# Experts' scatters that add into the output, full lists, a number row in PSUM, and a threshold search of three bits a round

### Which function is being tuned?

```
probs = softmax(x @ gate_w.T + gate_b);  topw, topi = top_k(probs, 2)
w_te  = weight of expert e for token t where e is one of the two, else -1
sel_w, sel_idx = top_k(w_te.T, cap)          # cap = int(1.2 * 8192 / 8) = 1228
h   = gelu(x[sel_idx] @ w1[e] + b1[e])       # 128 -> 512
out = (h @ w2[e] + b2[e]) * max(sel_w, 0)    # 512 -> 128
result = x_in + zeros.at[sel_idx].add(out)   # a token gets 0, 1 or 2 experts' rows
```

### Which lines change?

- The recurrence stage no longer zeroes `expert_out`, which is gone. SyncE stores each finished block of x2 straight to `out`.
- The experts' scatters go to `out` and add (`compute_op=ALU.add`). The final stage is gone. At each expert's first scatter GpSimd waits until all scatters of the expert before have landed, and at the first of all until x2 is in `out`.
- Each list is filled up to 1280 places with tokens that the expert doesn't take, whose weight in `wsel` = weight x taken is zero. `valid`, `spare`, `ycol` and `scat` are gone, `indices` has two steps, and the gather's row numbers serve the scatter too. Five more 128x512 operations in the rank stage give the untaken tokens their positions. The rows have 128 + 8 columns; the weights are stored in the rank stage, and GpSimd's first gather waits for this.
- The one-hots compare `list_lo` with a float32 row of numbers in PSUM bank 1, copied there at the stage's start. The transposes of even and odd blocks share bank 0, and `turn(n)` waits for `evac(n - 1)`. At the start `hidden(0)` stands ahead of `turn(1)`.
- The search takes three bits a round, ten rounds, unrolled. Of a round's seven values VectorE counts three, as before; ScalarE takes the other four as sums of signs, `Sign(value - weight)`. Two selections and a maximum replace the comparison and the predicated copies. A last step tries the threshold's next float.

The core of the diff (constants, buffers and the final stage's removed lines cut):

```diff
                 def factors(dve):
                     link = Chain(dve, s_rr)
-                    link(nc.vector.memset(zero[:], 0.0))
...
-                        sp.wait_ge(s_rr, 1)
-                        for n in range(ZC):
-                            sp.dma_start(y_dram[n * ZW:(n + 1) * ZW, :].rearrange("(p r) w -> p (r w)", p=P),
-                                         zero[:]).then_inc(s_yz, 16)
-                        sp.wait_ge(s_yz, ZC * 16)
+                        for i in range(NBLK):
+                            sp.wait_ge(s_rr, 3 + i + 1)
+                            sp.dma_start(out_rows[i * BLK:(i + 1) * BLK, :].rearrange("(t p) d -> p t d", p=P),
+                                         x2[:, i * BLK:(i + 1) * BLK].rearrange("p (t d) -> p t d", t=4)).then_inc(s_out, 16)
...
-                        link(nc.vector.tensor_copy(wdest[:, :, 0, :], wt[:]))
-                        link(nc.vector.scalar_tensor_tensor(out=wdest[:, :, 1, :], in0=oh2[:], scalar=float(T),
-                                                            in1=per_tile(C("token")), op0=ALU.mult, op1=ALU.add))
-                        nc.vector.tensor_copy(iota_b[:], C("iota")).then_inc(s_sc, 1)
+                        dve.sem_inc(s_sc, 1)
...
+                        for i in range(ROUNDS):
+                            link(nc.vector.tensor_tensor(cand[:], taken[:, 0:1].bitcast(I32).broadcast_to((P, CANDS)),
+                                                         bits[:, i * CANDS:(i + 1) * CANDS], ALU.bitwise_or))
+                            for c in range(DC):
+                                ins = nc.vector.tensor_scalar(above[:, c, :], weights, candf[:, c:c + 1], None,
+                                                              ALU.is_ge, ALU.add, accum_out=count[:, c:c + 1])
+                            link(ins)
+                            dve.wait_ge(s_thr, i + 1)
+                            nc.vector.scalar_tensor_tensor(out=taken[:, 1:1 + DC], in0=ps[:, 1, 0:DC], scalar=float(CAP),
+                                                           in1=candf[:, 0:DC], op0=ALU.is_ge, op1=ALU.mult)
+                            link(nc.vector.scalar_tensor_tensor(out=taken[:, 1 + DC:], in0=ps[:, 1, DC:CANDS],
+                                                                scalar=float(T - 2 * CAP), in1=candf[:, DC:],
+                                                                op0=ALU.is_le, op1=ALU.mult))
+                            link(nc.vector.tensor_reduce(taken[:, 0:1], taken[:], AX.X, ALU.max))
...
+                        for i in range(ROUNDS):
+                            act.wait_ge(s_t, 4 * i + 3)
+                            for c in range(AC):
+                                nc.scalar.activation(below[:, c, :], weights, ACT.Sign, scale=-1.0,
+                                                     bias=cand[:, DC + c:DC + c + 1].bitcast(F32),
+                                                     accum_out=signs[:, c:c + 1]).then_inc(s_ca, 1)
...
+                            nc.tensor.matmul(ps[:, 1, 0:DC], C("same_expert"), count[:], start=True, stop=True)
+                            pe.wait_ge(s_ca, AC * (i + 1))
+                            nc.tensor.matmul(ps[:, 1, DC:CANDS], C("same_expert"), signs[:], start=True, stop=True)\
+                                .then_inc(s_thr, 1)
...
+                        nc.vector.tensor_tensor(wsel[:], wt[:], sel[:], ALU.mult).then_inc(s_w8, 1)
                         dve.wait_ge(s_q, 3)
                         ranks()
+                        link(nc.vector.tensor_tensor(room[:], incl[:, NT - 1, :], ps[:, 2, (NT - 1) * E:NT * E], ALU.add))
+                        link(nc.vector.scalar_tensor_tensor(out=aa[:], in0=rank[:], scalar=-2.0, in1=per_tile(C("token")),
+                                                            op0=ALU.mult, op1=ALU.add))
+                        link(nc.vector.tensor_tensor(aa[:], aa[:], per_expert(room[:]), ALU.add))
+                        link(nc.vector.tensor_tensor(bb[:], aa[:], sel[:], ALU.mult))
+                        link(nc.vector.tensor_tensor(aa[:], aa[:], bb[:], ALU.subtract))
+                        link(nc.vector.tensor_tensor(rank[:], rank[:], aa[:], ALU.add))
...
-                        link(nc.vector.scalar_tensor_tensor(out=lo[:], in0=lo[:], scalar=1.0, in1=sel[:],
-                                                            op0=ALU.add, op1=ALU.mult))
-                        link(nc.vector.tensor_scalar(lo[:], lo[:], -1.0, None, ALU.add))
-                        link(nc.vector.tensor_scalar(one_up[:], C("partition"), 1.0, None, ALU.add))
+                    @block.sync
+                    def _(sp):
+                        sp.wait_ge(s_w8, 1)
+                        sp.dma_start(rows_dram.rearrange("(t p) w -> p t w", p=P)[:, :, P:XW], wsel[:]).then_inc(s_row, 16)
...
+                                if n == 0:
+                                    pool.wait_ge(s_row, 16)
...
                                 pool.wait_ge(s_ys, m + 1)
+                                if m == 0:
+                                    pool.wait_ge(s_out, 16 * NBLK)
+                                elif m % NB2 == 0:
+                                    for u in range(NBUF):
+                                        pool.wait_ge(s_sc[u], 32 * (m // NB2))
                                 for t in range(2):
+                                    x = m % NB2 * 2 + t
                                     nc.gpsimd.indirect_dma_start(
-                                        out=y_dram, in_=yw[:, m % NBUF, t, :], in_offset=None,
-                                        out_offset=bass.IndirectOffsetOnAxis(ap=scat[:, m % NBUF, t:t + 1], axis=0),
+                                        out=out_rows, in_=yw[:, m % NBUF, t, :], in_offset=None,
+                                        out_offset=bass.IndirectOffsetOnAxis(ap=gather_i[:, m // NB2, x:x + 1], axis=0),
+                                        compute_op=ALU.add,
...
-                            nc.vector.tensor_tensor(one_hot[:, n % NO, :, :], iota_b[:].unsqueeze(1).broadcast_to((P, CH, P)),
+                            nc.vector.tensor_tensor(one_hot[:, n % NO, :, :], ps[:, 1, 0:P].unsqueeze(1).broadcast_to((P, CH, P)),
...
+                        nc.vector.tensor_copy(ps[:, 1, 0:P], C("iota")).then_inc(s_it, 1)
+                        dve.wait_ge(s_it, 1)
                         payload(0)
...
                         collect(1, 1)
+                        hidden(0)
                         turn(1)
-                        hidden(0)
```

More of the change, by code:

```diff
@@ L1343, in routing @@
                 n1 = psb("n1", [P, NT])
-                wdest = psb("wdest", [P, NT, 2, E])
-                thr, cand = psb("thr", [P, 1], I32), psb("cand", [P, CANDS], I32)
-                take = psb("take", [P, CANDS], I32)
-                count = psb("count", [P, CANDS])
-                above = psb("above", [P, CANDS, TE], BF16)
+                cand = psb("cand", [P, CANDS], I32)
+                thr = psb("thr", [P, 1])
+                taken = psb("taken", [P, 1 + CANDS])
+                count, signs = psb("count", [P, DC]), psb("signs", [P, AC])
+                above, below = psb("above", [P, DC, TE], BF16), psb("below", [P, AC, TE], BF16)
                 thr8, room = psb("thr8", [P, E]), psb("room", [P, E])
                 pos_i = psb("pos_i", [P, NT, E], I32)
-                s_w, s_z, s_xh, s_tp, s_lt, s_lg, s_lo, s_c, s_row = (
-                    psem(n) for n in ("weights", "zero", "normed", "turned", "lt", "logits", "logits_out", "chain",
-                                      "rows_stored"))
+                s_w, s_z, s_xh, s_tp, s_lt, s_lg, s_lo, s_c = (
+                    psem(n) for n in ("weights", "zero", "normed", "turned", "lt", "logits", "logits_out", "chain"))
                 NB = 4
@@ L1501, in _ @@
                         link = Chain(dve, s_t)
+                        candf = cand[:].bitcast(F32)
                         link(nc.vector.tensor_copy(weights, ps[:, 0, :]))
[L1503 to L1509 removed]
+                        link(nc.vector.memset(taken[:, 0:1], 0.0))
+                        for i in range(ROUNDS):
[3 more added lines that the diff above has]
+                                ins = nc.vector.tensor_scalar(above[:, c, :], weights, candf[:, c:c + 1], None,
                                                               ALU.is_ge, ALU.add, accum_out=count[:, c:c + 1])
@@ new lines, in _ @@
+                        link(nc.vector.tensor_scalar(above[:, 0, :], weights, candf[:, 0:1], None,
+                                                     ALU.is_ge, ALU.add, accum_out=count[:, 0:1]))
+                        dve.wait_ge(s_thr, ROUNDS + 1)
+                        link(nc.vector.scalar_tensor_tensor(out=taken[:, 1:2], in0=ps[:, 1, 0:1], scalar=float(CAP),
+                                                            in1=candf[:, 0:1], op0=ALU.is_ge, op1=ALU.mult))
```

(25 more changed lines are left out.)

123 lines of the change are left out of this document (33 added, 90 removed).

### What did one profiled run look like?

One profiled execution on the slowest core, in us unless ns is written; L12 is line 12 of the kernel. 1 busy time (PEld: TensorE's weight loads), 2 busy tenths in 40 slices (PEclk: granted clock), 3 DMA queues, 4 the chain that ended last, 5 costly groups with the idle time before them and its releaser, 6 DMA issues. The chain is left out here.

```text
span 1856.6 us, 28343 instructions
## 1 busy us (share of the span) xinstructions
PE 1220.7 (66%) x10289; PEld 890.3 (48%) x10289; DVE 1170.9 (63%) x2653; ACT 638.6 (34%) x942; POOL 384.6 (21%) x380
## 2 busy tenths in 40 slices
PE   4489456868678695867768478986565124867750
PEld 2257344645555463655546245763345113757650
DVE  1343465877867777787778544438976667666524
ACT  2234333444535344454535224433421001322220
POOL 6640000000000000000000008303300004788750
PEclk9789756878878787888879778997765555998995
DMA  4210000000000000000000000004012002222329
GB/s 68 35 23 0 6 1 1 2 1 1 1 2 2 1 1 1 2 1 1 1 1 1 1 1 12 0 0 184 0 36 61 6 0 55 57 66 56 70 44 270
DMA packets 61045, 49.91 MB, mean 27 GB/s; under 512 B 15872, under 2 KB 54784, under 8 KB 59904
## 3 DMA queue, kind: packets, MB, share of 16 engines
q0 software_dynamic: 7168, 15.35, 5.1%
q1 hardware_dynamic: 45440, 28.77, 5.0%
q10 hardware_dynamic: 8320, 4.19, 0.8%
HBM read 25.75 MB, written 22.54 MB: 26 GB/s over the span
## 5 line engine op out<-in xcount | busy, mean ns | idle before, releaser
L1115 POOL CAST at_cp<-at_cn 128x128 f32<-128x128 bf16 x64 | 16.9, 300 | 926.9 <-DVE at_cn L650 732.4
L657 DVE TENSOR_TENSOR at_ee<-ps,at_ee 128x1024 f32<-128x1024 f32 x128 | 150.9, 1220 | 63.9 <-PE ps L856 61.7
L1013 ACT ACTIVATE at_ee<-ps 128x2048 f32<-128x2048 f32 x64 | 120.2, 1877 | 71.5 <-PE ps L809 71.1
L1664 POOL DMA_INDIRECT ex_xg<-expert_rows,gather_i x80 | 94.8, 1185 | 213.4 <-DVE gather_i L1714 189.4
L1852 ACT ACTIVATE ex_ht<-ps,ex_bs 128x256 f32<-128x256 f32 x160 | 66.9, 471 | 192.3 <-PE ps L1803 188.1
L387 PE MATMUL ps<-f_lt,f_w 128*128 128x512 f32 x256 | 127.1, 643 | 7.5 <-ACT f_lt L427 7.5
L433 ACT ACTIVATE f_ht<-ps,b1c 128x512 f32<-128x512 f32 x128 | 88.0, 687 | 122.4 <-PE ps L387 122.4
L856 PE MATMUL ps<-at_wm,at_ctm 32*128 32x256 f32 x1024 | 107.8, 427 | 30.4 <-DVE at_wm L670 17.2
L396 PE MATMUL ps<-f_w,f_ht 128*128 128x128 f32 x1024 | 118.9, 275 | 0.0
L396 PEld LDWEIGHTS ps<-f_w,f_ht 128*128 128x128 f32 x1024 | 116.9, 192 | 1.9 <-issue 1.9
L809 PE MATMUL ps<-at_qf,at_kf 32*128 32x256 f32 x1024 | 86.5, 456 | 41.5 <-ACT at_ee L1013 26.1
(11 more groups left out here) (249 smaller groups left out, 2540.1 us busy)
## 6 DMA issues: line engine op xcount, KB each, us to landing
expert_out<-re_zero SPq DMA_DIRECT2D x8, 1024.0 KB, 10.7
fin_y<-expert_out SPq DMA_DIRECT2D x16, 512.0 KB, 6.3
expert_rows<-ro_xh SPq DMA_DIRECT2D x16, 256.0 KB, 2.3
ex_we<-in_ew_dram SPq DMA_DIRECT2D x16, 256.0 KB, 4.0
out_dram<-x ACTq DMA_DIRECT2D x8, 512.0 KB, 5.9
ex_xg<-expert_rows,gather_i POOLq DMA_INDIRECT x80, 3.6
expert_out<-ex_yw,ex_scat POOLq DMA_INDIRECT x80, 2.5
x<-in_emb_dram,ids POOLq DMA_INDIRECT x64, 3.4
```

Source lines behind the costliest of these rows:

```text
L657: nc.vector.tensor_tensor(e2, ps[:, j:j + 2, :].rearrange("p b w -> p (b w)"), e2, ALU.mult)\
L1013: nc.scalar.activation(ee[:, b % 2, t, :, :].rearrange("p h w -> p (h w)"), ps[:, 4:8, :].rearrange("p b w -> p (b w)"), ACT.Exp).then_inc ...
L1664: nc.gpsimd.indirect_dma_start(out=xg[:, n % NBUF, t, :], out_offset=None, in_=rows_dram, in_offset=bass.IndirectOffsetOnAxis(ap=gather_i[ ...
```

### How fast was the old version?

| | us |
|---|---|
| median of 3 runs | 1866.31 |
| the profiled execution | 1858.4 |
| its span | 1856.6 |
| TensorE busy, weight loads busy | 1220.7, 890.3 |
| VectorE busy | 1170.9 |
| ScalarE busy | 638.6 |
| GpSimd busy | 384.6 |

### What happened to the run time?

Faster: a run takes 3.2% less time than it did.

The changed kernel takes 1807.3 us, the median of 4 runs (1804.5 to 1815.4), against 1869.4 for the kernel before beside it (1862.6 to 1875.4): ratio 0.968, 95% interval 0.963 to 0.972, so 62 us less. In a second session it was 1813.7 against 1863.2: 0.971 (0.968 to 0.975), 50 us less. The forecast was 1793. The sign is right and the time lies within the range, but by a mixture of cases, and in part by luck: rival C came true in full, and half of what it cost was made up by terms that turned out larger than forecast.

The account below looks back on a forecast made before the run. GpSimd was taken as the experts' bound by a small margin, the TensorE-VectorE cycle right behind. Terms -46.4 - 1.8 + 1.2 - 17.5 + 3.3 - 8.6 - 2.4 = -72.2 gave 1786, with most of the median's 7.9 offset 1793; range 1770 to 1820.

Parts of the forecast that it names:

- rival C: Experts' scatters: an adding scatter costs GpSimd more to issue, +0.5 us each, +23 us, about 1815; chance 0.14.
- Final stage: End of kernel: the stage goes, the last scatter's landing and block's close remain; -46.4 us (bounds -53.4 and -43).
- The part that the prediction couldn't see: Between the last scatter's landing and the next stage: 5.5 us of unknown content, kept though they might vanish.
- Recurrence and routing: Zero buffer's memset goes, -1.8 us; routing around the search loses and gains instructions, +1.2; store of weights costs 0.
- Search: Threshold search: ten rounds of 4.95 us plus exact step and copy, 53.0 instead of 70.5 us: -17.5 (bounds -25.5 and -9).
- rival A: More is gained: ScalarE's readout in the search hides (-8), or 5.5 us at the end vanish; 1780; chance 0.20.
- Experts, start: Experts' stage start: earlier first gather -0.5 us, new order delays the first weigh +3.8; term +3.3 (bounds 0 and +5).
- Experts, middle and tail: Number row in PSUM frees GpSimd: middle -8.6 us; tail -2.4, from -4.8 of lateness and +2.4 of waits.
- The boundary waits: Experts' tail: GpSimd, without slack, waits at two expert boundaries for earlier scatters to land, +2.4 us.
- rival D: Adding scatters' rows land one after the other; gain gone at a 16.3 us landing, 1926 at 25 us; chance 0.06.

Follow-up runs that it names:

- kernel 10: Changed kernel with turn(1) ahead of hidden(0) again at the start, timed beside the changed kernel: 1806.6 us, ratio to before 0.970.
- kernels 5: Changed kernel with turn(1) ahead of hidden(0) again at the start, one earlier run: 1793.5 us.
- kernel 4: Kernel before with the number row in PSUM, both transposes in one bank and the wait in turn, nothing else: 1850.6 us, ratio 0.993.
- kernel 11: Changed kernel with old start order, 80-row last column, eight gather buffers, scatters queued ahead of gathers, payload's first comparison against PSUM: 1806.8 us, ratio 0.969.
- kernels 7: Changed kernel with eight buffers of gathered rows instead of five, one run: 1817.8 us.
- kernel 1: Changed kernel with plain scatters that overwrite instead of adding, experts' sums left out: 1781.2 us, ratio to before 0.955.

### Why the prediction came out as it did

**Final stage (-46.4, measured -48.8).** Right. Behind the last scatter nothing but its landing and the block's close is left, 6.1 us. The part that the prediction couldn't see and kept in full mostly went with the block behind it: 8.5 us were allowed for.

**Recurrence and routing (-1.8, +1.2 around the search).** The memset went, and the step behind it starts at the same time only as the tower ended 2.3 us later; the sixteen stores delay the stage by at most 0.4. At the routing's start VectorE waits 2.24 us for a DMA, by the profile that of the search's bit table, which grew from 45 to 70 columns, instead of 1.31, and the steps behind it are 0.5 us later: a term that the sum did not have. The 1.4 us ahead of the search came in full: the last product before it ends 0.9 us later than in the kernel before, and the search starts 0.5 earlier. The weights' store is issued at 1499.04 and lands in 7.9 us, long before the first gather at 1525.7: nothing, as forecast.

**Search (-17.5, measured -23.9).** The mechanism is right, the round was sized too long: 4.34 us, not 4.95. One round in the timeline:

```profile
1439.57 0.17 DVE L1492 TENSOR_TENSOR ro_cand<-ro_taken,ro_bits 128x7 int32<-128x7 int32 x1
1439.77 0.72 ACT L1522 ACTIVATE ro_below<-ro_n,ro_cand 128x512 bf16<-128x512 f32 x1 [1.42 <-DVE ro_cand L1492]
1440.40 0.19 ACT L1522 ACTIVATION_READ_ACCUMULATOR ro_below<-ro_n,ro_cand 128x1 f32 x1
1440.49 0.71 ACT L1522 ACTIVATE ro_below<-ro_n,ro_cand 128x512 bf16<-128x512 f32 x1
1442.52 0.19 ACT L1522 ACTIVATION_READ_ACCUMULATOR ro_below<-ro_n,ro_cand 128x1 f32 x1
1442.76 0.59 PE L1532 MATMUL ps<-ro_signs,const 128*128 128x4 f32 x2 [0.25 <-ACT ro_below L1522]
1443.45 0.16 DVE L1500 SCALAR_TENSOR_TENSOR ro_taken<-ps,ro_cand 128x3 f32<-128x3 f32 x1 [1.59 <-PE ps L1532]
1443.91 0.17 DVE L1492 TENSOR_TENSOR ro_cand<-ro_taken,ro_bits 128x7 int32<-128x7 int32 x1
```

ScalarE's readout takes 0.19, close to the 0.2 taken, but it overlaps its neighbours: activations start 0.70 to 0.72 apart, and the second matmul starts 3.19 us into the round, not 3.5. The two selections, the maximum and their links take 0.46 (1443.45 to 1443.91), not 0.75: a linked step of seven columns is 0.2, and the forecast took 0.32. 0.3 + 0.3 a round and ten rounds are the 6 us. The overlap of the readout, 3 of the 6, is the first half of rival A, which had 8 for it; the short links were in no rival.

**Experts, start (+3.8, measured +1.3).** The order costs 5.0 to 5.6 us here, not 3.8, and a gain beside it was left out. `hidden(1)`, eight products, in the kernel before, in the changed one and in kernel 10, columns as in the tables by stage:

```profile
1563.04:1566.35 3.31, 3.31 (x16) 2.68 (x13) 1.20 (x6) 0.84 (x2) 1.26 (x2) 0.59 0.38 43
1543.17:1546.50 3.33, 3.33 (x15) 2.69 (x12) 0.34 (x2) 0.84 (x2) 0.00 (x0) 0.57 0.00 0
1541.09:1543.06 1.97, 1.97 (x16) 1.72 (x13) 0.34 (x2) 0.82 (x2) 0.00 (x0) 1.00 0.00 0
```

In kernels 5 and 10 the granted clock is at its full 2.4 GHz in this step (1.00), and in the changed kernel it is 0.57, which costs 1.4 us on top of the 3.8. With the new order it is 0.50 to 0.58 in all eight profiles; with the old order it is 1.00 in kernels 4, 5 and 10, but 0.59 in the kernel before and 0.57 in kernel 11, with the same 2.7 and 1.1 us of idle TensorE ahead of the two collects before the step. So the order alone does not set it, and what does is not shown. Against this cost, with the old order the stretch is 22.0 us, 3.7 under before. 1.3 comes from the clock and half a us from the shorter weigh. The other 1.8 are that block 1 is turned earlier: `hidden(0)` starts 8.4 us behind the first gather in kernel 10, 10.2 in the kernel before. It is not the stretched gathers that are missing, as kernel 4, in which only the first one is, has 10.2 too. In both of these TensorE waits for block 0's rows (0.7 and 1.1 us), in kernel 10 it does not. A gather's median landing is 3.6 us in both, and 2.5 to 2.7 in the kernels with the change's rows of 136 columns instead of 144; whether the shorter rows are the reason is not shown.

**Experts, middle and tail (-11, measured +15.0).** The step that failed. That a one-hot with its row in PSUM leaves GpSimd alone was right, and its 13.4 us (8.6 and 4.8) were too small: 20 to 25, since the free cycle is 28.1 us a round, not 29.2, and the tail lost its lateness whole. What the sum had at nothing was the issue of a scatter that adds. The prediction bounded its landing, took +1.5 for it and left the issue at 1.00; it takes 1.58. GpSimd's block is 2 x (1.58 + 0.98) + 4 x 0.30 = 6.3 us, measured 6.4, a round of five 32, above the 28.1 of the other two: it becomes the bound for the whole stage, and 36 us come back. Rival C had the mechanism, an issue longer by 0.5, and in its 1815 the place and nearly the size of the sum: +12 for this stage (-11 + 23), measured +15. That is two errors against each other, since both the issue's cost and the gain by the row were larger. The time fell 8 us below it, near the 6 that the search gave beyond its term.

**The boundary waits (+2.4).** Not there. Between an expert's last scatter and the next one's first stand two gathers at every boundary, 4.5 us from start to start, and a landing takes 3.3; only where two blocks of scatters stood back to back with no gathers between, in kernels 7 and 11, was there one of 2.3 to 2.4.

**The landing (rival D).** 3.3 us, against 2.3 for the plain scatter in kernel 1: nothing of rows that go one after the other, and D falls. The Trainium skill (DMA: Bandwidth & Descriptors, Latency and other measured facts) has at least about 800 ns for a round trip to HBM, an estimate of 3.3 us from the 2.5 of before; the trace agrees.

### What carries over to other kernels?

When a change puts another kind of instruction in place of one, price it on each of the resources that it takes: here the time to issue, the time to land, and the order that it needs. If no row shows the price and the engine is close to being the bound, the price stands in the sum, times its count, and not only in a rival: 80 issues turned 0.6 us each into 36 us of the stage. And if a queue is full from its first to its last entry (busy time plus gaps equals the stretch), only what shortens or removes entries of that queue, or lets it start earlier, moves the end; run-ahead and faster neighbours don't.

### What was not expected of the hardware?

- An adding indirect scatter of 128 rows of 512 bytes takes GpSimd 1.58 to 1.62 us to issue, a plain one 0.98 to 1.00, a gather 0.97. At 80 rows they take 1.45 (adding) and 0.93 (gather).
- It lands in 3.3 us instead of 2.3.
- A gather or plain scatter whose issue starts inside a one-hot with both inputs in SBUF ends 0.8 to 0.9 us behind it, an adding scatter 1.5. Three gathers that started within its first 0.03 us were not held (0.95 to 0.97 us). With one input in PSUM none was.
- Gathers of 136 columns landed in 2.5 to 2.7 us in the changed kernel and its variants, those of 144 columns in 3.6 in the kernel before and kernel 4.
- ScalarE's accumulator readout takes 0.19 us but overlaps: 128x512 activations with it are 0.71 apart.
- The same tower takes 1249 to 1273 us from one profiled execution to the next, with the granted clock.
